# A sorted mixture of experts: one of 16 token groups run densely through all eight experts

### What is the reference?

```python
w = weights[conditions]                        # one 32 x 32 matrix per item
z = einsum('bct,bcd->bdt', x, w)               # 64 x 32 x 256
probs = softmax(einsum('bsh,he->bse', z, Wr))  # 8 experts
topk_w, topk_idx = top_k(probs, 2)
topk_w = topk_w / sum(topk_w)
combine = einsum('bsk,bske->bse', topk_w, one_hot(topk_idx, 8))
g = einsum('bsh,ehi->besi', z, Wg)             # 256 -> 176
u = einsum('bsh,ehi->besi', z, Wu)
y = einsum('besi,eih->besh', silu(g) * u, Wd)  # 176 -> 256
out = x + einsum('bse,besh->bsh', combine, y)
```

### Which lines change?

One group of 128 rows, the last, is no longer sorted: it goes through all eight experts in eight steps of its own, where the hidden rows are weighted by the row's weight for that expert (zero for six of eight) and the eight down products are summed in one PSUM bank. Four of these steps stand between sorted tiles (after tiles 8, 16, 24 and 32), four behind the last. The sorted tiles go from 39 to 37, the steps of the loop from 39 to 45. The transposes of z use one PSUM bank where they used two. In the index chain the running count over groups is a scan on VectorE, slots are counted instead of tiles, and some operations fall away or move ahead; constants that were built between the diagonal blocks and the low halves of the weights are built earlier. All reads of the tail are issued from one queue. The core of the diff:

```diff
-MAGIC = 12582912.0
+MAGIC = 12582912.0 * 128
...
-    PAIRS = 2 * TOK
+    GS = G - 1
+    SORTED = GS * P
+    PAIRS = 2 * SORTED
...
-    JC = 8
+    JC = 6
+    HC = 2 * GS // JC
+    DENSE_AFTER = (8, 16, 24, 32)
...
-        zt_bank = [ps_a[:, n, 0:KT * P] for n in range(2)]
+        zt_bank = ps_a[:, 0, 0:KT * P]
+        dense_bank = ps_a[:, 1, 0:H]
...
+        SECOND_MAX = 7
+        HALF = (P - 1) / 2.0
+        count_v = count[:, :, :].rearrange("p e g -> p (e g)")
+
+        DENSE_Z = DENSE_AFTER[0] + 1
+        order = []
+        for t in range(NTILE):
+            order.append((t, None))
+            if t in DENSE_AFTER:
+                order.append((None, DENSE_AFTER.index(t)))
+        order += [(None, e) for e in range(len(DENSE_AFTER), E)]
+        STEPS = len(order)
+        step_of = [order.index((t, None)) for t in range(NTILE)]
+
+        def z_number(t, e):
+            return DENSE_Z if t is None else t + (t >= DENSE_Z)
+
+        def next_z(n):
+            if n + 1 < STEPS and order[n + 1][1] in (None, 0):
+                return order[n + 1]
+            return None
...
-                at = slice(c * TG, (c + 1) * TG)
+                at = slice(c * TG, min((c + 1) * TG, GS))
                 sp.dma_start(y_first[:, at, :], y_view[:, 0, at, :]).then_inc(first_in[c], DMA)
+                sp.dma_start(y_second[:, at, :], y_view[:, 1, at, :]).then_inc(second_in[c], DMA)
...
+            dve.wait_ge(consts, CONST_IOTA)
+            dve.tensor_scalar(pos_h[:, :, :], pos_iota[:, :].unsqueeze(2).broadcast_to((P, P, JC)), -HALF, None,
+                              ALU.add).then_inc(dve_consts, 1)
+            dve.tensor_copy(tile_h[:, :, :], tile_iota[:, :].unsqueeze(2).broadcast_to((P, NT40, 2 * GS))).then_inc(dve_consts, 1)
+            for n, sign in enumerate((1.0, -1.0)):
+                dve.tensor_scalar(tok_sign[:, n, :], tok_iota[:, :], sign, None, ALU.mult
+                                  ).then_inc(dve_consts, 1)
+            dve.wait_ge(dve_consts, 5 + E + 4)
             dve.wait_ge(cond_in, DMA)
...
-            dve.tensor_copy(second_rel[:, :], best[:, 2, :]).then_inc(second_done, 1)
             routed(dve.tensor_tensor(pick[:, :, :], left[:, :, :], per_token(2), ALU.subtract))
             routed(dve.scalar_tensor_tensor(pick[:, :, :], pick[:, :, :], 0.0, rank_v, ALU.is_ge, ALU.mult))
             routed(dve.reduce_max(best[:, 3, :], pick[:, :, :], AX_X))
             routed(dve.tensor_tensor(top[:, 1, :, :], pick[:, :, :], per_token(3), ALU.is_equal))
-            dve.tensor_tensor(count[:, :, :], top[:, 0, :, :], top[:, 1, :, :],
+            dve.tensor_tensor(count[:, :, :], top[:, 0, 0:GS, :].rearrange("p g e -> p e g"),
+                              top[:, 1, 0:GS, :].rearrange("p g e -> p e g"),
                               ALU.add).then_inc(count_ready, 1)
-            dve.wait_ge(rep_ready, 1)
-            dve.tensor_copy(count_rep[:, :], rep_bank).then_inc(rep_done, 1)
+            dve.wait_ge(count_ready, 1)
+            dve.tensor_tensor_scan(count_run[:, :, :].rearrange("p e g -> p (e g)"),
+                                   run_mask[:, :, :].rearrange("p e g -> p (e g)"), count_v, 0.0,
+                                   ALU.mult, ALU.add).then_inc(run_ready, 1)
             dve.wait_ge(pos_ready, 1)
-            routed(dve.tensor_tensor(tile_cmp[:, :, :], num_bank.unsqueeze(2).broadcast_to((P, E, G)),
-                                     full_tiles[:, :, :].broadcast_to((P, E, G)), ALU.is_gt))
-            routed(dve.tensor_reduce(tiles_e[:, :], tile_cmp[:, :, :], AX_X, ALU.add))
-            routed(dve.tensor_tensor_scan(first_tile[:, 1:E + 1], ones_e[:, :], tiles_e[:, :], 0.0,
-                                          ALU.mult, ALU.add))
-            routed(dve.tensor_tensor(slot_all[:, :, :], pos_bank.rearrange("p (g e) -> p g e", e=E),
-                                     first_tile[:, 0:E].unsqueeze(1).broadcast_to((P, G, E)), ALU.add))
-            routed(dve.tensor_tensor(slot_pick[:, :, :, :], top[:, :, :, :],
-                                     slot_all[:, :, :].unsqueeze(1).broadcast_to((P, 2, G, E)), ALU.mult))
+            routed(dve.tensor_scalar(slots_e[:, :], num_bank, HALF, MAGIC, ALU.add, ALU.add))
+            routed(dve.tensor_tensor_scan(first_slot[:, 1:E + 1], minus_magic[:, :], slots_e[:, :], 0.0,
+                                          ALU.add, ALU.add))
+            routed(dve.scalar_tensor_tensor(slot_all[:, :, :], pos_bank.rearrange("p (e g) -> p g e", e=E), -HALF,
+                                            first_slot[:, 0:E].unsqueeze(1).broadcast_to((P, GS, E)),
+                                            ALU.add, ALU.add))
+            routed(dve.tensor_tensor(slot_pick[:, :, :, :], top[:, :, 0:GS, :],
+                                     slot_all[:, :, :].unsqueeze(1).broadcast_to((P, 2, GS, E)), ALU.mult))
             routed(dve.tensor_reduce(slot[:, :], slot_pick[:, :, :, :].rearrange("p c g e -> p (c g) e"),
                                      AX_X, ALU.add))
-            routed(dve.tensor_scalar(slot_r[:, :], slot[:, :], (P - 1) / (2.0 * P), MAGIC,
-                                     ALU.subtract, ALU.add))
-            routed(dve.tensor_scalar(slot_tile[:, :], slot_r[:, :], MAGIC, None, ALU.subtract))
-            routed(dve.scalar_tensor_tensor(slot_pos[:, :], slot_r[:, :], MAGIC, slot[:, :],
-                                            ALU.subtract, ALU.subtract))
-            routed(dve.tensor_tensor(in_tile[:, :, :], slot_tile[:, :].unsqueeze(1).broadcast_to((P, NT40, 2 * G)),
+            routed(dve.tensor_scalar(slot_tile[:, :], slot[:, :], MAGIC, MAGIC, ALU.add, ALU.subtract))
+            routed(dve.tensor_tensor(slot_pos[:, :], slot[:, :], slot_tile[:, :], ALU.subtract))
+            routed(dve.tensor_tensor(in_tile[:, :, :], slot_tile[:, :].unsqueeze(1).broadcast_to((P, NT40, 2 * GS)),
                                      tile_h[:, :, :], ALU.is_equal))
             dve.tensor_tensor(in_tile_tok[:, :, :], in_tile[:, :, :],
                               tok_sign[:, :, :].rearrange("p c g -> p (c g)").unsqueeze(1)
-                              .broadcast_to((P, NT40, 2 * G)), ALU.mult).then_inc(hot_ready, 1)
-            for n in range(4):
+                              .broadcast_to((P, NT40, 2 * GS)), ALU.mult).then_inc(hot_ready, 1)
+            for n in range(HC):
                 dve.tensor_tensor(at_pos[:, n, :, :],
                                   slot_pos[:, n * JC:(n + 1) * JC].unsqueeze(1).broadcast_to((P, P, JC)),
-                                  pos_neg[:, :, :], ALU.is_equal).then_inc(hot_ready, 1)
...
-            routed(dve.tensor_scalar(second_off[:, :], inv_bank, -1.0, None, ALU.mult))
-            routed(dve.tensor_tensor(tok_abs[:, :], inv_bank, second_off[:, :], ALU.max))
+            routed(dve.tensor_scalar(tok_abs[:, :].bitcast(I32), inv_bank.bitcast(I32), 0x7FFFFFFF, None,
+                                     ALU.bitwise_and))
...
+                if e is None:
+                    dve.tensor_tensor(hid[:, n % 2, :], gu_bank[n % 2][:, I:GU], silu_g[:, n % 2, :], ALU.mult
+                                      ).then_inc(hid_done, 1)
+                else:
+                    dve.scalar_tensor_tensor(hid[:, n % 2, :], gu_bank[n % 2][:, I:GU], comb[:, e:e + 1],
+                                             silu_g[:, n % 2, :], ALU.mult, ALU.mult).then_inc(hid_done, 1)
...
+                    routed(dve.tensor_scalar(comb[:, :], top[:, 0, GS, :], weight[:, 0, GS:G], None, ALU.mult))
+                    routed(dve.scalar_tensor_tensor(comb[:, :], top[:, 1, GS, :], weight[:, 1, GS:G], comb[:, :],
+                                                    ALU.mult, ALU.add))
...
+            for n in range(STEPS - 1):
+                dve_step(n)
+            weighted_sum(0)
+            dve_step(STEPS - 1)
+            for c in range(1, TC - 1):
+                weighted_sum(c)
+            dve.wait_ge(down_ready, STEPS)
+            routed(dve.tensor_tensor(x_sb[:, GS, :], dense_bank, x_sb[:, GS, :], ALU.add))
+            weighted_sum(TC - 1)
...
-            pe.matmul(rep_bank, count_v, ones[:, :], start=True, stop=True).then_inc(rep_ready, 1)
-            pe.matmul(pos_bank, below[:, :], count_v, start=True, stop=False)
-            pe.wait_ge(rep_done, 1)
-            pe.matmul(pos_bank, count_rep[:, :], before_group[:, :, :].rearrange("p g e -> p (g e)"),
-                      start=False, stop=True)
-            pe.matmul(num_bank, count_rep[:, :], own_expert[:, :], start=True, stop=True).then_inc(pos_ready, 1)
+            pe.matmul(pos_bank, not_below[:, :], count_v, start=True, stop=False)
+            pe.wait_ge(run_ready, 1)
+            pe.matmul(pos_bank, ones[:, :], count_run[:, :, :].rearrange("p e g -> p (e g)"), start=False, stop=True)
+            pe.matmul(num_bank, ones[:, :], count_run[:, :, GS - 1], start=True, stop=True).then_inc(pos_ready, 1)
...
```

(184 more changed lines are left out.)

121 lines of the change are left out of this document (45 added, 76 removed).

### What does the profiler show before the change?

The page is one execution under the profiler, slowest core; times in us unless marked ns, Lnnn a source line. Parts: engine busy times, 40 slices in busy tenths (PEclk is TensorE's granted clock), DMA queues, the critical chain, the costliest instruction groups (busy, mean ns, idle before and its releaser), DMA issues.

```text
span 162.7 us, 3122 instructions
## 1 busy us (share of the span) xinstructions
PE 120.7 (74%) x854; PEld 112.0 (69%) x854; DVE 89.7 (55%) x229; ACT 75.1 (46%) x194; POOL 87.1 (54%) x111
## 2 busy tenths in 40 slices
PE   6589897872499999999999999999997992000000
PEld 6489895662379999999999999999996881000000
DVE  1113999799985654454554454554444341038992
ACT  3115989698026556556555556555535451000000
POOL 3953000003787777777777777777777777400000
PEclk9999999997559999999999999999999999555555
DMA  3989987670333332233333243233334322079996
GB/s 96 279 204 291 350 215 245 230 262 0 99 97 97 99 112 92 92 93 105 91 101 99 93 125 92 83 97 97 97 97 96 103 73 97 1 254 327 375 383 210
DMA packets 20619, 24.59 MB, mean 151 GB/s; under 512 B 2522, under 2 KB 18266, under 8 KB 20604
## 3 DMA queue, kind: packets, MB, share of 16 engines
q1 hardware_dynamic: 12428, 10.63, 21.5%
q0 software_dynamic: 3824, 9.58, 19.5%
q10 hardware_dynamic: 4352, 4.20, 7.4%
HBM read 16.00 MB, written 9.31 MB: 156 GB/s over the span
## 4 chain that ended last, share of the span: by engine, by line
PE 51%; DVE 20%; DMA 12%; issue 5%; POOL 5%; SPq 2%; POOLq 1%; ACT 1%; DVEq 0%; ACTq 0%
PE ps_a L752 21%; PE ps_b L774 15%; PE ps_b L762 6%; DMA gu_stage<-y_dram 5%; PE ps_a L740 5%; DMA x_sb<-x 4%; DMA y_dram<-cond_diag,scatter_idx 3%; POOL y_dram L348 3%; PE ps_a L661 2%; DVE x_sb L631 2%; DVE w_lo L494 2%; DVE cond_diag L259 2%; PE ps_b L652 2%; POOL xt_sb L341 2%; DVE x_sb L636 2%
## 5 line engine op out<-in xcount | busy, mean ns | idle before, releaser
L341 POOL DMA_INDIRECT xt_sb<-z_dram,gather_idx x39 | 39.1, 1003 | 36.5 <-DVE gather_idx L571 24.9
L348 POOL DMA_INDIRECT y_dram<-cond_diag,scatter_idx x39 | 39.2, 1006 | 11.9 <-issue 10.4
L607 DVE TENSOR_TENSOR ht_lo<-ps_b,ht_hi 88x256 fp32r<-88x256 f32 x39 | 16.4, 420 | 25.9 <-ACT ht_hi L434 25.9
L752 PE MATMUL ps_a<-w_hi,zt_hi 128*128 x78 | 23.4, 382 | 0.6 <-ACT zt_hi L415 0.6
L422 ACT ACTIVATE xt_sb<-ps_a 128x176 f32<-128x176 f32 x39 | 12.4, 317 | 24.4 <-PE ps_a L752 24.2
L428 ACT ACTIVATE cond_diag<-ps_b 128x256 f32<-128x256 f32 x39 | 15.0, 385 | 18.5 <-PE ps_b L774 12.4
L600 DVE TENSOR_TENSOR xt_sb<-ps_a,xt_sb 128x176 f32<-128x176 f32 x39 | 13.3, 341 | 17.5 <-ACT xt_sb L422 17.4
L774 PE MATMUL ps_b<-w_hi,ht_hi 88*128 x78 | 18.9, 324 | 2.0 <-ACT ht_hi L434 2.0
L752 PE MATMUL ps_a<-w_lo,zt_hi 128*128 x78 | 19.6, 333 | 0.0
L752 PE MATMUL ps_a<-w_hi,zt_lo 128*128 x78 | 19.5, 332 | 0.0
L740 PE MATMUL ps_a<-ident,xt_sb 128*128 128x128 f32 x78 | 15.5, 282 | 4.7 <-DVE w_lo L584 4.7
(11 more groups left out here) (119 smaller groups left out, 174.8 us busy)
## 6 DMA issues: line engine op xcount, KB each, us to landing
x_sb<-x SPq DMA_DIRECT2D x4, 512.0 KB, 7.2
z_dram<-z_rows SPq DMA_DIRECT2D x4, 512.0 KB, 3.4
gu_stage<-y_dram SPq DMA_DIRECT2D x8, 256.0 KB, 7.7
d_stage<-y_dram ACTq DMA_DIRECT2D x8, 256.0 KB, 8.0
out<-x_sb ACTq DMA_DIRECT2D x8, 256.0 KB, 5.7
gu_stage<-w_gate SPq DMA_DIRECT2D x4, 352.0 KB, 5.7
gu_stage<-w_up SPq DMA_DIRECT2D x4, 352.0 KB, 6.7
d_stage<-w_down SPq DMA_DIRECT2D x4, 352.0 KB
```

What stands on the lines that cost most here:

```text
L341: pool.indirect_dma_start(out=z_in[:, t % ZB, :], out_offset=None, in_=z_dram, in_offset=bass.IndirectOffsetOnAxis(ap=gather_idx[:, t:t + ...
L348: pool.indirect_dma_start(out=y_dram, out_offset=bass.IndirectOffsetOnAxis(ap=scatter_idx[:, t:t + 1], axis=0), in_=y_sb[:, t % YB, :], in ...
L607: dve.tensor_tensor(ht_lo[0:IH, t % 2, :, :].rearrange("p k s -> p (k s)"), ht_bank[t % 2], ht_hi[0:IH, t % 2, :, :].rearrange("p k s -> p ...
L752: last = pe.matmul(gu_bank[t % 2], zt[:, t % 2, k, :], w[:, k, bass.ds(offsets[t], GU)], start=(m == 0), stop=(m == len(parts) - 1))
```

### What were the times without the change?

| what | value |
| --- | --- |
| median of 3 runs | 163.07 us (162.95 to 163.99) |
| the profiled execution | 164.43 us, span 162.7 us |
| TensorE busy | 120.7 us (74%) |
| VectorE busy | 89.7 us (55%) |
| GpSimd busy | 87.1 us (54%) |
| ScalarE busy | 75.1 us (46%) |
| TensorE's clock in the tile loop, 46 to 118 us | 0.98 of full speed |
| DMA share in the tail, 142 to 162.7 us | 0.89 to 0.90 |

### Did it help?

Slower: a run takes 1.5% more time than it did.

The changed kernel took 166.24 us (median of 4 runs, 165.05 to 166.57), the kernel before 163.01 us in the same comparison: ratio 1.0153, 95% interval 1.0082 to 1.0224. It became slower by about 1.5%, where 158.8 us had been forecast. Ratios here are estimated from runs in the chip's fast state alone, so they are not exactly the quotients of the medians. The profiled execution took 166.03 us, its span is 164.3 us. The profiled execution of before lay 1.4 us above its median, so the two spans, 162.7 and 164.3 us, show only half of the difference.

A forecast was written before the change was run, and what follows sets the result against it. GpSimd's indirect transfers set the end before; after the change TensorE's 45 steps were to set the last scatter, 3.7 us earlier. With 0.6 us from the tail: 163.07 - 3.7 - 0.6 = 158.8 us, range 156.4 to 161.2.

The forecast's parts named there:

- the forecast gain: Last scatter issued 3.7 us earlier than before, at 136.2 us, plus an estimated 0.6 us from the tail.
- GpSimd's share: Four transfers fewer, 5.2 us, and an index chain about 2 us shorter; GpSimd alone issues its last scatter at about 133 us.
- TensorE would take over: In the loop, 45 steps for 39 make TensorE take back some 3 us of what GpSimd saves.
- TensorE's loop too starts 2 us earlier: At the loop's start, a condition: step 2 begins at 48.1 us instead of 50.06.
- The steps: TensorE's loop: 38 steps of 2.20 us bring step 40, the last sorted tile, to 131.7 us.
- the four dense steps at the end hide behind the scatter's landing and the read-back: In the tail: these steps add no time, and carrying 15 groups of 16 saves an estimated 0.6 us.
- The way to the other side: Shared bank for z's transposes: 0.2 us wait per step, 7.6 us over 38 steps, about 166 us; slower overall given 0.04.
- the copy: Behind the last sorted tile: from its down product's end at 135.7 us to the last scatter at 136.2 us.

### Why was the prediction wrong?

The main cause: the change moved the end from GpSimd to TensorE, and TensorE, given 45 steps for 39, started its loop hardly earlier, because its second load of weight offsets into registers took 4.30 us where it had taken 1.84 us. So the forecast gain was used up: the last scatter was issued at 139.84 us, before the change at 139.87 us. What made the kernel slower than before, and not merely as fast, is in the traces the stretch behind that scatter, 24.5 us instead of 22.8. With only the split of the offsets put back from 19 to 20, the load took 1.37 us, the loop began at 39.50 us instead of 41.81, the last scatter was issued at 137.18 us instead of 139.84, and the kernel took 0.994 of the time of before instead of 1.015. What then still kept the change from a real gain is the dense steps themselves: without them, with that group's work left out, the kernel took 0.954 of the time of before (156.3 us).

- GpSimd's share was forecast well. The index chain was to be about 2 us shorter, and the first gather came 2.7 us earlier (36.33 us instead of 39.05). GpSimd alone was to issue its last scatter at about 133 us; without the dense steps it did so at 131.62 us.
- That TensorE would take over was forecast as well, but only as a loss of some 3 us out of that gain. It took all of it: the last scatter, forecast at 136.2 us, came at 139.84 us.
- The step that failed first is the condition that TensorE's loop too starts 2 us earlier, for which no reason was given. Step 2 was to start at 48.1 us and started at 49.67 us, 0.4 us earlier than before. The profile of before put TensorE's wait there down to the low halves of the weights, which did end it; the register loads just ahead of it, 37.73 to 41.19 us then, were not looked at. Once the low halves came earlier and the loads took longer, the loads set the start. That is 1.6 us of the miss. With the split put back, step 2 started at 46.75 us: 2.3 us of the 2.9 us come from the loads; the other 0.6 us go with TensorE's granted clock, which was full from 45 us there and from 49 us in the changed kernel.
- The steps were mis-sized: 2.20 us forecast, 2.24 us measured over the 38 steps to the last sorted tile, 1.5 us. The dense steps took as long as sorted ones although their z is transposed only once: at the end of the loop they start 2.2 us apart. In the step ahead of such a one, where no transpose of z covers the gating, the chain of waits goes through the gating on ScalarE and VectorE (84.72 to 85.42 us, for one). Half a microsecond fell once, where VectorE computes the rows' weights, now with two operations more for the dense group (54.84 to 56.07 us), and TensorE waits 0.46 us for the gating behind them.
- From the end of the down product to the issue of the last scatter 0.5 us were taken and 1.2 us measured (138.66 to 139.84 us); GpSimd no longer has a stock of finished tiles, so this latency now counts.
- That the four dense steps at the end hide behind the scatter's landing and the read-back failed too. The tail, from the last scatter's issue to the end, was to be 0.6 us shorter than before, as it carries 15 groups of 16, and was 1.7 us longer (24.5 us against 22.8). VectorE took the last dense step's gating only after the first weighted sum, and the other sums resumed at 150.00 us. Without the dense steps the tail took 22.9 us in the trace, so about 1.6 us go with them, and the 0.6 us did not appear. With only the first sum moved behind the last dense step the gap went and the tail took 23.4 us in the trace, but the kernel took 165.85 us, no clear gain, and with the second results read from GpSimd's queue as well it took 166.25 us. How the 1.6 us divide is therefore not settled. In the kernel before, putting all reads on one queue made the time 1.018 times as long; that it costs the changed kernel anything was not shown, and the tail of 22.9 us was read on one queue.
- The way to the other side that was named, a wait in each step for the bank that the transposes now share, was not the cause, although the time it gave, about 166 us, is the one measured: the chain of waits holds no split of z once the loop runs, and the steps grew by 0.04 us, not 0.2. That its number came out is a coincidence.

The terms add up in the traces: 1.6 us for the start, 1.5 us for the steps, 0.7 us for the copy and 2.2 us for the tail are 6.0 us, against a span 5.9 us above the forecast one (162.7 - 3.7 - 0.6 = 158.4 us, measured 164.3). The medians are further apart, 166.24 us against the forecast 158.8: the forecast took its savings, read from an execution of 164.43 us, off the median of 163.07 us, and where that execution was 1.4 us longer than the median no trace shows.

### What carries over to other kernels?

When an engine is relieved, the next one sets the end, and everything ahead of that one counts, also what a profile doesn't count as busy: ask for the lines of register loads and other sequencer work next to the start of the loop that is to move. A constant that follows from a size (here a split at about half the number of tiles) can change the cost of an instruction when the size changes; put such a number back by itself before blaming the idea. Work moved from a saturated engine pays only up to the slack of the engine that takes it: four of the dense steps, 9 us, stood ahead of the last sorted tile, and the last scatter came 8.2 us later than without the dense steps (139.84 against 131.62 us).

### What did the runs show that was not expected?

The duration of a register load depends on more than the number of values. First loads, from the start of the row, took 1.56 us (20 offsets, before), 1.55 us (20, with the split put back) and 2.02 us (19, in the changed kernel). Second loads took 1.84 us (19 offsets, 80 bytes into the row), 1.37 us (17 offsets, 80 bytes in) and 4.30 us (18 offsets, 76 bytes in, the changed kernel), and the 4.30 us came back within 0.01 us in the three other profiled kernels that split the offsets at the 19th. Start and length changed together in these runs, so which of the two makes the slow load stays open.

The loop's first steps ran at TensorE's lower clock. In every profiled kernel the granted clock fell to 0.50 of full speed (1.2 GHz) while TensorE had no matmul between the index chain and the loop, and when it rose again differed from one execution to the next. With the same slow load, the changed kernel and the one with the first weighted sum moved behind the last dense step had 0.50 up to 48 us and took 7.9 us from the first transpose to step 2; the kernel without dense steps and the one that also read the second results from GpSimd's queue had full speed from 47 us on and took 7.1 us.

The first read of the tail landed 4.2 us after its issue in the changed kernel and 4.6 us in the one with the offsets split at 20, 2.7 to 2.8 us in five others, the kernel before among them. In those two an instruction fetch ran beside the first reads; DMA queues of the changed kernel from 142 to 146.5 us, and of the kernel with the offsets split at 20 from 139.5 to 144.2 us (packets, MB, share):

```profile
q1 hardware_dynamic: 863, 0.84, 60.9%
q8 instruction: 1, 0.02, 2.1%
```

```profile
q1 hardware_dynamic: 835, 0.81, 55.2%
q8 instruction: 1, 0.02, 2.5%
```

In the kernel with the first sum moved, no fetch ran from 142.6 us to the first landing. With the experts fixed when the kernel is built, a fetch ran just as the first read was issued, from 138.1 to 139.1 us, and that read landed after 2.8 us. So it is a coincidence in time, not tested by itself. The Trainium skill ("Runtime: NRT & Kernel Launch", Instruction fetch mechanics) calls the crossing of such a 16 KiB block mostly hidden; whether it is here, no run isolates.

TensorE's steps were shorter with the experts, and so the weights' addresses, fixed when the kernel is built: 83.3 us instead of 85.1 us for the same 38 steps (from 47.58 and from 49.67 us), which is 0.05 us a step.
